# A Macaron block with a selective scan: value projection in plain float32, one Softplus activation, deeper h and dbx, sums six places behind the scans

## The diff under test

The value projection multiplies float32 operands directly, in place of three products of high and low parts. The step size is one Softplus activation read from PSUM, in place of Abs, Relu, Exp, a later Ln and an addition on GpSimd. h has four buffers in place of two and dbx three in place of two. Sums stand six phases behind the scans in place of four, and the turning of h moves to the same six. The statistics of the first normalisation move from slot 9 to 10.

```diff
+H_DEEP = 4
+DBX_DEEP = 3
-SUM_LATER = 4
+SUM_LATER = 6
-ORDER = (some("K1", 0, 3) + some("R1", 0, 0, 1, 2, 3)
+ORDER = (some("K1", 0, 0, 1, 2, 3) + some("R1", 0, 0, 1, 2, 3)
...
-         + some("T1", -1, 2) + some("V2", 2, 2) + some("T1", -1, 3) + some("V2", 2, 3)
-         + some("K1", -1, 0, 1, 2))
+         + some("T1", -1, 2) + some("V2", 2, 2) + some("T1", -1, 3) + some("V2", 2, 3))
-PE_COST = {"T": 0.8, "Z": 0.5, "C": 0.3, "V": 0.25}
-PE_STEPS = {"T": 1, "Z": 1, "K": DG, "R": DG, "V": 3 * DG, "P": DG, "C": 1, "D": 1}
-ACT_STEPS = {"T": 2, "Z": 1, "K": 3, "R": 1, "V": 0, "P": 2, "C": 1, "D": 2}
-LATER = dict(T=0, Z=1, K=1, R=1, V=0, P=1, C=0, D=0, mix=1)
-LOGARITHMS = 4
-STATS_SLOT = 9
+PE_COST = {"T": 0.8, "Z": 0.5, "C": 0.3}
+PE_STEPS = {"T": 1, "Z": 1, "K": DG, "R": DG, "V": DG, "P": DG, "C": 1, "D": 1}
+ACT_STEPS = {"T": 2, "Z": 1, "K": 2, "R": 1, "V": 0, "P": 2, "C": 1, "D": 1}
+LATER = dict(T=0, Z=1, K=1, R=1, V=0, P=1, C=0, D=1, mix=1)
+STATS_SLOT = 10
...
-                elif what == "D" and step == 0:
-                    act.activation(dt[:, j % 2, k], src, ACT.Abs)
                 elif what == "D":
-                    act.activation(relu[:, k], src, ACT.Relu).then_inc(free, 1)
+                    act.activation(dt[:, j % 2, k], src, ACT.Softplus).then_inc(free, 1)
...
-            def exponential(it, j, g):
-                act.activation(dt[:, j % 2, g], dt[:, j % 2, g], ACT.Exp, scale=-1.0).then_inc(exp_done, 1)
-            def logarithms(it, j):
-                for g in range(DG):
-                    act.activation(dt[:, j % 2, g], dt[:, j % 2, g], ACT.Ln, bias=1.0).then_inc(log_done, 1)
...
-                dve.tensor_tensor_scan(h[:, n % 2, g], dec[:, unit % 2], dbx[:, n % 2, g],
+                dve.tensor_tensor_scan(h[:, (N * j + n) % H_DEEP, g], dec[:, unit % 2],
+                                       dbx[:, (N * j + n) % DBX_DEEP, g],
...
                 if piece[0] == "V":
-                    return ((key_low if part == 1 else key_high)[:, c, cols].bitcast(F32R),
-                            (w_v_low if part == 2 else w_v_high)[:, c].bitcast(F32R))
+                    return key[:, c, cols], w_v[:, c]
...
-                    n, unit = phase // 4, phase % 4
-                    if n and it.has(1):
-                        turn_h(it, it.i - 1, n - 1, unit)
-                    if n == 0 and it.has(2):
-                        turn_h(it, it.i - 2, N - 1, unit)
+                    if phase >= SUM_LATER and it.has(1):
+                        turn_h(it, it.i - 1, phase - SUM_LATER)
+                    if phase < SUM_LATER and it.has(2):
+                        turn_h(it, it.i - 2, phase - SUM_LATER + PHASES)
```

More of the change, by code:

```diff
@@ L6 @@
 F32 = mybir.dt.float32
-F32R = mybir.dt.float32r
 ALU = mybir.AluOpType
@@ L68, in timetable @@
     pool = [[] for _ in range(N)]
-    begun_at, filled_at, read_at, split_at, normed_at = {}, {}, {}, {}, {}
+    begun_at, filled_at, read_at, normed_at = {}, {}, {}, {}
     steps = [(lag, p, k, s) for p, k, lag in ORDER for s in range(PE_STEPS[p[0]])]
@@ L94, in timetable @@
         read_at[p, k] = at
[L95 to L102, removed]
     for p, k in in_turn:
@@ L118, in timetable, with check_order @@
         normed_at[kind] = at
-    check_order(begun_at, filled_at, read_at, split_at, normed_at)
+    check_order(begun_at, filled_at, read_at, normed_at)
     return pe, act, dve, pool
-def check_order(begun_at, filled_at, read_at, split_at, normed_at):
+def check_order(begun_at, filled_at, read_at, normed_at):
     for piece in ("T1", "T2", "Z"):
@@ L132, in check_order @@
         assert begun_at["K" + which, 0] > max(read_at["T" + which, g] for g in range(DG)), ("K", which)
-        assert begun_at["V" + which, 0] > max(split_at["K" + which, g] for g in range(DG)), ("V", which)
+        assert begun_at["V" + which, 0] > max(read_at["K" + which, g] for g in range(DG)), ("V", which)
     assert begun_at["P", 0] > max(read_at["Z", g] for g in range(DG))
@@ L186, in macaron_kernel @@
         w_k = sb("w_k", [P, DG, D])
-        w_v_high = sb("w_v_high", [P, DG, D])
-        w_v_low = sb("w_v_low", [P, DG, D])
+        w_v = sb("w_v", [P, DG, D])
         w_x = sb("w_x", [P, DG, PROJ])
@@ L206, in macaron_kernel @@
         carry = sb("carry", [P, 2, 2, DG])
-        relu = sb("relu", [P, DG, T])
-        key_high = sb("key_high", [P, DG, T])
-        key_low = sb("key_low", [P, DG, T])
+        key = sb("key", [P, DG, T])
         gate = sb("gate", [P, TT, D])
@@ L218, in macaron_kernel @@
         b_all = sb("b_all", [P, 2, BG, T])
-        dbx = sb("dbx", [P, 2, DG, T])
-        h = sb("h", [P, 2, DG, T])
-        w_v_raw = h[:, 0]
+        dbx = sb("dbx", [P, DBX_DEEP, DG, T])
+        h = sb("h", [P, H_DEEP, DG, T])
         state = sb("state", [P, N, DG])
@@ L234, in macaron_kernel @@
         consts = sem("consts")
-        v_scaled = sem("v_scaled")
-        v_high = sem("v_high")
         a_exp = sem("a_exp")
@@ L250, in macaron_kernel @@
         squared = sem("squared")
-        rounded = sem("rounded")
-        key_split = sem("key_split")
         x_added = sem("x_added")
-        exp_done = sem("exp_done")
-        log_done = sem("log_done")
-        dt_ready = sem("dt_ready")
         u_ready = sem("u_ready")
@@ L307, in _ @@
             for dst, src in ((eye[:], ident), (mu[:, 0], mu_r), (mu[:, 1], mu_k), (b_x[:], xp_b),
-                             (neg_a[:], a_log), (w_k[:], wk_t), (w_r[:], wr_t), (w_v_raw, wv_t), (w_x[:], xp_t),
+                             (neg_a[:], a_log), (w_k[:], wk_t), (w_r[:], wr_t), (w_v[:], wv_t), (w_x[:], xp_t),
                              (w_dt[0:RANK, :], dt_t), (w_dt[RANK:RANK + 1, :], dt_b)):
@@ L365, in _ @@
             pool.tensor_scalar(one_mu[:], mu[:], -1.0, 1.0, ALU.mult, ALU.add)
-            pool.tensor_scalar(w_v_raw, w_v_raw, 0.25, None, ALU.mult).then_inc(v_scaled, 1)
-            pool.wait_ge(v_high, 1)
-            pool.tensor_tensor(w_v_low[:].bitcast(F32R), w_v_raw, w_v_high[:], ALU.subtract)
+            pool.tensor_scalar(w_v[:], w_v[:], 0.25, None, ALU.mult).then_inc(consts, 1)
             pool.wait_ge(a_exp, 1)
@@ L393, in add @@
                     x_added, 1)
-            def step_sizes(it, j):
-                for g in range(DG):
[L398 to L406, removed]
             def driving_terms(it, j):
@@ L413, in driving_terms @@
                 for g in range(DG):
-                    pool.wait_ge(dt_ready, after(DG * j + g + 1))
+                    pool.wait_ge(*read_through(it, j, "D", g))
                     pool.tensor_tensor(u[:, g], dt[:, j % 2, g], z_t[:, g], ALU.mult).then_inc(u_ready, 1)
             def save_state(j, n):
-                pool.tensor_tensor(state[:, n, :], h[:, n % 2, :, T - 1], ones[:], ALU.mult).then_inc(saved, 1)
+                pool.tensor_tensor(state[:, n, :], h[:, (N * j + n) % H_DEEP, :, T - 1], ones[:],
+                                   ALU.mult).then_inc(saved, 1)
             def drive(it, j, n):
-                if (at := after(DG * (N * j + n - 1))) is not None:
+                if (at := after(DG * (N * j + n - DBX_DEEP + 1))) is not None:
                     pool.wait_ge(scanned, at)
[L424 to L427, removed]
+                    save_state(*divmod(N * j + n - DBX_DEEP, N))
                 if n == 0:
@@ L433, in drive @@
                 b_n = b_all[:, (n // BG) % 2, n % BG].unsqueeze(1).broadcast_to([P, DG, T])
-                pool.tensor_tensor(dbx[:, n % 2], u[:], b_n, ALU.mult).then_inc(dbx_ready, 1)
+                pool.tensor_tensor(dbx[:, (N * j + n) % DBX_DEEP], u[:], b_n, ALU.mult).then_inc(dbx_ready, 1)
             def body(it):
@@ L442, in body @@
                             add(it, j, what[1], k)
-                        if what[0] == "K":
-                            split_key(it, j, what[1], k)
                         if what[0] == "N":
                             scale_and_shift(it, j, KIND[what[1]])
-                        if what == "dt":
-                            step_sizes(it, j)
                 if it.has(0):
@@ L458, in _ @@
             act.activation(neg_a[:], neg_a[:], ACT.Exp).then_inc(a_exp, 1)
-            act.wait_ge(v_scaled, 1)
-            act.copy(w_v_high[:].bitcast(F32R), w_v_raw).then_inc(v_high, 1)
-            act.wait_ge(consts, 2)
+            act.wait_ge(consts, 3)
             def decay(it, j, unit):
@@ L466, in decay @@
                 if n == 0:
-                    act.wait_ge(dt_ready, after(DG * j + g + 1))
+                    act.wait_ge(*read_through(it, j, "D", g))
                 if (at := after(N * DG * j + unit - 1)) is not None:
@@ L499, in read_bank @@
                             act.wait_ge(scratch_in, at)
[L500 to L507, removed]
                     if what == "C":
@@ L521, in read_bank @@
                 elif what == "K" and step == 0:
-                    act.activation(relu[:, k], src, ACT.Relu).then_inc(free, 1)
```

(35 more changed lines are left out.)

## What the kernel has to compute

```python
# feed-forward, twice
xr = mu_r * x + (1.0 - mu_r) * x_prev
xk = mu_k * x + (1.0 - mu_k) * x_prev
r = sigmoid(xr @ W_r.T)
k_act = square(relu(xk @ W_k.T))
out = r * (k_act @ W_v.T)
# selective scan, N = 16 states per channel
dt_r, Bm, C = split(x @ x_proj_w.T + x_proj_b, [64, 80])
dt = softplus(dt_r @ dt_proj_w.T + dt_proj_b)
dA = exp(dt * A)                        # per state
dBX = (dt * x) * Bm                     # per state
h[t] = dA[t] * h[t - 1] + dBX[t]
y = sum over the states of h * C
# the block
x = x + 0.5 * ffn(layernorm(x))
x = x + scan(layernorm(x))
x = x + 0.5 * ffn(layernorm(x))
```

## Where the time went without the edit

| | |
|---|---|
| time, median of 3 runs | 4674.96 us (4674.61 to 4677.0) |
| span of the profiled execution | 4670.9 us, 53883 instructions |
| TensorE matmul (PE) busy | 4037.4 us (86%) |
| VectorE (DVE) busy | 4481.1 us (96%) |
| ScalarE (ACT) busy | 2974.2 us (64%) |
| GpSimd (POOL) busy | 3508.6 us (75%) |
| scans that read a state, 1536 | 1957.4 us, mean 1274 ns |
| sums, 2048 | 1493.0 us, mean 729 ns |
| decays, 2048 | 1416.8 us, mean 692 ns |
| table loads of ScalarE, 65 | 1283 ns each |

### Profiler output for the unedited kernel

The page is one execution under the profiler, slowest core; times in us unless marked ns, Lnnn a source line. Parts: engine busy times, 40 slices in busy tenths (PEclk is TensorE's granted clock), DMA queues, the critical chain, the costliest instruction groups (busy, mean ns, idle before and its releaser), DMA issues. The chain is left out here.

```text
span 4670.9 us, 53883 instructions
## 1 busy us (share of the span) xinstructions
PE 4037.4 (86%) x17664; PEld 2493.5 (53%) x17664; DVE 4481.1 (96%) x5729; ACT 2974.2 (64%) x4899; POOL 3508.6 (75%) x2188
## 2 busy tenths in 40 slices
PE   5788988988998888988988988988988988988866
PEld 3455555555555555555555555555555555555544
DVE  1899999999999999999999999999999999999995
ACT  3566766666766666766666766666766666766653
POOL 2777777787887777887787877777877777877773
PEclk8799999999999999999999999999999999999978
DMA  1011110111110111110111110111110111110110
GB/s 67 28 41 46 50 48 30 50 49 47 51 51 28 50 46 50 50 50 29 50 46 50 50 46 33 50 46 50 51 46 32 50 46 51 50 46 33 41 41 23
DMA packets 73304, 209.42 MB, mean 45 GB/s; under 512 B 6273, under 2 KB 6529, under 8 KB 72642
## 3 DMA queue, kind: packets, MB, share of 16 engines
q1 hardware_dynamic: 73026, 205.98, 12.7%
HBM read 171.35 MB, written 34.60 MB: 44 GB/s over the span
## 5 line engine op out<-in xcount | busy, mean ns | idle before, releaser
L434 POOL TENSOR_TENSOR dbx<-u,b_all 128x2048 f32<-128x2048 f32 x512 | 2332.8, 4556 | 0.1
L471 ACT ACTIVATE dec<-dt,neg_a 128x512 f32<-128x512 f32 x2048 | 1416.8, 692 | 1394.8 <-DVE h L602 1373.3
L602 DVE TENSOR_TENSOR_SCAN h<-dec,state,dbx 128x512 f32<-128x512 f32 x1536 | 1957.4, 1274 | 5.8 <-POOL dbx L434 5.0
L703 PEld LDWEIGHTS h_tok<-eye,h 128*128 128x128 f32 x8192 | 1013.0, 144 | 1415.4 <-DVE h L602 644.7
L703 PE MATMUL h_tok<-eye,h 128*128 128x128 f32 x8192 | 1293.7, 282 | 472.6 <-DVE h L602 401.1
L618 DVE SCALAR_TENSOR_TENSOR xs<-h_tok,bc_tok,xs 128x512 f32<-128x512 f32 x2048 | 1493.0, 729 | 10.7 <-PE h_tok L703 10.0
L753 PE MATMUL ring<-mixed,w_k 128*128 128x512 f32 x2048 | 1007.1, 606 | 39.2 <-DVE mixed L652 39.2
L753 PE MATMUL ring<-w_r,mixed 128*128 128x512 f32 x2048 | 993.6, 594 | 0.0
L602 DVE TENSOR_TENSOR_SCAN h<-dec,dbx 128x512 f32<-128x512 f32 x512 | 621.7, 1215 | 14.3 <-ACT dec L471 12.6
L392 POOL TENSOR_TENSOR xs<-xs,gated 128x512 f32<-128x512 f32 x256 | 326.9, 1283 | 333.6 <-DVE gated L666 330.4
L753 PEld LDWEIGHTS ring<-mixed,w_k 128*128 128x128 f32 x2048 | 351.7, 195 | 261.8 <-issue 259.1
(11 more groups left out here) (54 smaller groups left out, 3017.3 us busy)
## 6 DMA issues: line engine op xcount, KB each, us to landing
b_all<-scratch_b SPq DMA_DIRECT2D x256, 512.0 KB, 3.7
xs<-in_x SPq DMA_DIRECT2D x32, 1024.0 KB, 5.3
out_y<-xs SPq DMA_DIRECT2D x32, 1024.0 KB, 5.4
w_k<-in_wk_t SPq DMA_DIRECT2D x1, 1024.0 KB
w_r<-in_wr_t SPq DMA_DIRECT2D x1, 1024.0 KB
h<-in_wv_t SPq DMA_DIRECT2D x1, 1024.0 KB
scratch_b<-bc_t SPq DMA_DIRECT2D x64, 16.0 KB
w_x<-in_xp_t SPq DMA_DIRECT2D x1, 192.0 KB
```

What stands on the lines that cost most here:

```text
L434: pool.tensor_tensor(dbx[:, n % 2], u[:], b_n, ALU.mult).then_inc(dbx_ready, 1)
L471: act.activation(dec[:, unit % 2], dt[:, j % 2, g], ACT.Exp, scale=neg_a[:, g, n:n + 1]).then_inc(dec_ready, 1)
L602: dve.tensor_tensor_scan(h[:, n % 2, g], dec[:, unit % 2], dbx[:, n % 2, g], 0.0 if j % PER_BATCH == 0 else state[:, n, g:g + 1], ALU.mult ...
L703: ins = pe.transpose(h_tok[:, unit % 2, g * P:(g + 1) * P], h[:, m % 2, g, t * P:(t + 1) * P], eye[:])
```

## Timing with the edit

The edit cost 2.9% of the run time.

The changed kernel takes 4809.26 us (median of 4 runs, 4808.75 to 4809.29) against 4675.0 us: the ratio is 1.0286, 95% interval 1.0268 to 1.0304, so it is slower by 134 us. The profiled execution has a span of 4807.0 us against 4670.9 us.

What follows compares the result with a forecast made beforehand. The prediction took VectorE to bound the kernel. From 4675 us it took off 32 us for shorter ramps and added 150 us for scans waiting on table loads: 4793 us, 8 in 10 between 4735 and 4835.

Steps and rivals of the forecast that it cites:

- the switches of ScalarE's function table: Steady chunks: Softplus needs a table away from Exp, three pairs of loads make scans wait some 4.9 us a chunk, 150 us.
- the value projection in the ramps: Both ramps: sixteen plain float32 matmuls take 9.7 us against 20.7 us for 48 split ones, saving 22 us in all.
- The ramps as a whole: Start and end of the kernel: value projection, lost key split and shorter way to dt together save 32 us.
- The shorter way to dt: In the ramps: together with the lost key split it gives some 10 us more.
- The buffers: Steady stretch: deeper buffers buy nothing, as no wait there costs much.

## Looking back

### Why the prediction was right in its outcome, and which term was wrong

**The main cause: the switches of ScalarE's function table.** It was forecast that Softplus needs a table away from Exp, that decays stand between the four Softplus of a chunk, and that the three pairs of loads make the scans wait about 4.9 us a chunk, 150 us in all. The trace shows this pattern, three groups of load, Softplus, load around single decays, 188 loads in the loop, about 5.0 us of waiting a chunk, and 154.1 us of scans waiting for a decay in all; before the change it was 13.4 us. With Exp in place of Softplus, and so without these loads but with all else of the change, the kernel took 4652.08 us, 157 us less than the changed kernel and 24 us less than the kernel before; the scans waited 9.4 us for decays. So the loads are the whole loss. With Softplus alone put into the kernel before, it took 4887.98 us.

The arithmetic worked because it asked how long ScalarE needs from one decay to the next, against how long VectorE needs for the same phases. With two decay banks ScalarE is only a little early, 1.67 us ahead of the scan at the first load of a chunk in the changed kernel, where the forecast took some 1.5 us; anything longer than the phase plus that lead stops the scans. With all four Softplus behind one load, in a phase that is as bare (VectorE has only a scan and a sum there), the kernel took 4714.55 us: 62 us for one pair of loads, 67 us expected, and 1.82 us of waiting in a chunk. With two pairs moved beside the mixing of VectorE it took 4719.72 us, 68 us. In the chunks of that run in which TensorE's granted clock stayed at 1.00 VectorE stopped for 1.38 to 1.59 us, less than with one pair in a bare phase; in those with the clock at 0.50 it stopped for 2.90 to 3.19 us. So the price of a load hangs on what VectorE has to do at that place, and not on the number of loads alone.

The Trainium skill (ScalarE: Activation LUTs, the section on what ACT_TABLE_LOAD costs) gives about 1283 ns for a load and about 1380 ns for a drain, 2.66 us for each switch. The trace agrees on the load, 1.28 us, and not on the drain. A decay begun at 2104.09 us is followed by a load at 2104.80 us and by Softplus at 2106.09 us, so the next activation begins 2.00 us after the decay where it begins 0.63 us after it without a load: a switch costs 1.37 us, and the measurement decides. The Trainium skill (ScalarE: Activation LUTs, the section on table sets) has the rule to batch activations by table set. The run with all four Softplus behind one load bears it out, 4714.55 against 4809.26 us.

**The wrong step: the value projection in the ramps.** It was forecast that sixteen float32 products at 0.61 us take 9.7 us where the split products took 20.7 us, saved once at the start and once at the end, 22 us. The rows were misread. A float32 product appears as two matmul records, and the duration of a record overlaps that of its neighbours. From first start to last end, the sixteen products take 13.90 us. TensorE's timeline at the end of the changed kernel:

```profile
4772.44 13.89 PE L680 MATMUL ring<-w_r,mixed 128*128 128x512 f32 x32
4786.18 13.90 PE L680 MATMUL ring<-w_v,key 128*128 128x512 f32 x32
```

and the 48 split products at the end of the kernel before:

```profile
4652.18 1.49 PE L753 MATMUL ring<-w_v_high,key_high 128*128 128x512 f32 x4
...
4662.88 1.10 PE L753 MATMUL ring<-w_v_low,key_high 128*128 128x512 f32 x4
```

That is 4663.98 - 4652.18 = 11.8 us. At the start it is the same, 13.90 us (from 66.81 us) against 11.81 us (from 73.65 us), with the granted clock at 1.00 all four times. The plain projection is 2.1 us longer each time, not 11 us shorter, and TensorE became busier (4230.6 us against 4037.4). Where time is to be told from records that overlap, the way is from first start to last end, over the count of products.

**The ramps as a whole came out near the forecast by luck.** 32 us were forecast; without the table switches the change won 24 us. The value projection gave none of them. Nearly all come from the start; the end, from the start of the last scan, takes 74.2 us in the run without switches where it took 69.7 us. The first scan of the changed kernel, and then that of the kernel before:

```profile
114.99 4.57 DVE L530 TENSOR_TENSOR_SCAN h<-dec,dbx 128x512 f32<-128x512 f32 x4 [0.18 <-ACT dec L427]
```

```profile
136.38 4.57 DVE L602 TENSOR_TENSOR_SCAN h<-dec,dbx 128x512 f32<-128x512 f32 x4 [12.58 <-ACT dec L471]
```

It starts 21.4 us earlier. 6.0 us of this are there when the first statistics start (21.43 against 27.44 us), as the value weights are no longer split; when ScalarE reads the projection that dt is made of, 4.9 us are left (96.76 against 101.68 us). From there dt is complete in 10.7 us, where it took 23.0 us through the logarithm behind the mixes and an addition on GpSimd: 12.3 us. The last 4 us go with the order of pieces, which no run changed alone. In the kernel before, ScalarE's list had two key pieces ahead of the first decay, and they waited for TensorE until 129.64 and 133.02 us, with dt complete at 124.66 us; in the changed kernel these key pieces stand behind the first decays. The shorter way to dt was put, with the key split, at some 10 us, too low.

**The buffers.** It was said that the deeper buffers buy nothing as no wait in the steady stretch costs much. The run without table switches agrees: from the start of the first scan to that of the last it took 4460.1 us, against 4464.8 us in the kernel before. With the switches, the kernel before with Softplus alone had sums waiting 41.7 us for turned blocks of h, and the changed kernel 5.8 us. The six phases of distance between scan and turn, with four buffers of h, may be what lets TensorE go on while the scans stand; no run changed the distance alone, so this is read from two traces and not shown.

### What to carry to other kernels

One activation in place of five instructions is no gain if its function needs another table than the activation that feeds the bottleneck: count the switches, and weigh each against the lead of the engine behind and the work that this engine has at that place. Group such calls: one pair of loads cost 62 us here, three pairs 157 us. A group that stands where the bottleneck engine has other work can cost nearly nothing: in the kernel before, four logarithms between two loads lie beside the mixes of VectorE, and apart from the start the scans waited 0.8 us for decays in the whole run. No run put the four Softplus there as one group, so what that would give is open. Before moving a piece of work, look which PSUM banks it holds, since TensorE works through its list in order: with the Softplus moved beside the mixes it stood 1.63 us for a bank.

### What the runs showed of the hardware that was not expected

A stall of VectorE can come back through TensorE's clock. In the kernel before with Softplus alone, TensorE waited 5.95 us for a scan, its granted clock was then 0.50 for some 4 us, and a turn of h (four matmuls) took 1.11 us in place of 0.60; with two pairs of loads moved beside the mixes four value records took 3.62 us in place of 1.88 at the same clock. There the wait ahead of it was only 1.63 us. In 14 other chunks of the same run the granted clock stayed at 1.00, and in three of them TensorE had the same wait of 1.63 us at the same place (until 1080.03, 1506.32 and 2646.34 us), behind the same work. So the length of this wait alone does not decide it; what does, no run shows. The price does show: 1.38 to 1.59 us of waiting in a chunk with the clock at 1.00, 2.90 to 3.19 us with it at 0.50, so an estimated 15 us of the 20 us by which this run was slower than expected, from nine chunks with some 1.65 us more each.
